# Late output pieces of a recurrent layer moved from VectorE to GpSimd

### What is the reference?

```python
def step(carry, xt):
    pc, ph = carry
    ph_shift = jnp.pad(ph, ((0, 0), (0, 0), (1, 0)))[:, :, :-1]
    s2s = einsum('oc,bch->boh', W1_prev, ph_shift) + einsum('oc,bch->boh', W1_cur, ph) + b1
    g = xt + s2s
    o, f, i = sigmoid(g[:, 0:bo]), sigmoid(g[:, bo:2*bo]), sigmoid(g[:, 2*bo:3*bo])
    gg = tanh(g[:, 3*bo:4*bo])
    nc = f * pc + i * gg
    nh = o * tanh(nc)
    return (nc, nh), nh
c0 = zeros((b, bo, h))
_, hs = lax.scan(step, (c0, c0), xs)       # 256 steps, one per column
x = x + moveaxis(hs, 0, -1)
```

### What does the change do?

The halving moves from the late piece into ScalarE's edge copy, the late piece becomes a plain add on GpSimd, and VectorE no longer does any of it. GpSimd goes through the chunks by itself: it waits until the whole image is loaded, for a chunk's edge values, and from the third chunk on for the store that frees the buffer; each piece waits until the one before it is complete. The schedule `late_at`, which placed the pieces in steps, goes.

```diff
--- before.py
+++ after.py
@@ -1115,14 +1115,6 @@
             two = [(slice(0, P), a, a + r) for a in range(live, HALF, r)]
             return two + [(HIGH, a, a + r) for a in range(max(live - HALF, 0), min(live, HALF) if n < 4 else HALF, r)]
 
-        def late_at(t):
-
-            n, i = t // CW - 1, t % CW
-            if t < 4 * EPOCH:
-                i = i - CW // 4 if n == 0 else i
-                i = i // 4 * 2 + i % 4 - 2 if i >= 0 and i % 4 > 1 else -1
-            return (n, late(n)[i]) if n >= 0 and 0 <= i < len(late(n)) else None
-
         def last_late(n):
             return sum(len(late(k)) for k in range(n + 1))
 
@@ -1273,7 +1265,7 @@
                     if c == 1:
                         act.wait_ge(shift_ready[c], done(c, t - 1))
                     for of, at in ((LOW, rows(t0) - 1), (HIGH, rows(t0))):
-                        ins = nc.scalar.copy(edge[of, t0:t], hid[of, t0 % RING:t0 % RING + BATCH, at])
+                        ins = nc.scalar.activation(edge[of, t0:t], hid[of, t0 % RING:t0 % RING + BATCH, at], ACT.Copy, scale=0.5)
                     ins.then_inc(edge_kept, 1)
                 if len(now) == 2:
                     gates(1, t, *now[1][1:])
@@ -1373,18 +1365,6 @@
                 if i == len(pieces(m)) - 1:
                     ins.then_inc(finished, 1)
 
-            def late_output(n, piece):
-
-                of, a, b = piece
-                lanes, t0 = of.stop - of.start, CW * n
-                dve.wait_ge(edge_kept, (n + 1) * CW // BATCH)
-                while parts_in.n < len(PARTS) - 1:
-                    dve.wait_ge(img_loaded[parts_in.n], 32)
-                    parts_in.next()
-                h = edge[of, t0:t0 + CW].rearrange("p (a t) -> p a t", a=1).broadcast_to([lanes, b - a, CW])
-                v.scalar_tensor_tensor(out=chunk[of, n % 2, a:b], in0=h, scalar=0.5, in1=cells[of, a:b, PAD + t0:PAD + t0 + CW],
-                                       op0=ALU.mult, op1=ALU.add).then_inc(filled, 1)
-
             parts_in = Count(0)
             for t in range(STEPS):
                 m, tau = t // BATCH, t % BATCH
@@ -1393,14 +1373,10 @@
                     new_cell(c, t, r0, r1)
                     if c == 0 and len(now) == 2 and m and tau < len(pieces(m - 1)):
                         output(m - 1, tau)
-                    if c == 1 and late_at(t):
-                        late_output(*late_at(t))
                     new_hidden(c, t, r0, r1)
                 if len(now) == 1:
                     if m and tau < len(pieces(m - 1)):
                         output(m - 1, tau)
-                    if late_at(t):
-                        late_output(*late_at(t))
             for c in range(2):
                 dve.wait_ge(shift_ready[c], done(1, STEPS - 1))
             for i in range(len(pieces(STEPS // BATCH - 1))):
@@ -1410,6 +1386,20 @@
         def _(pl):
             nc.gpsimd.memset(ones[:], 1.0).then_inc(cleared, 1)
             nc.gpsimd.memset(hid[:], 0.0).then_inc(cleared, 1)
+            for part in img_loaded:
+                pl.wait_ge(part, 32)
+            for n in range(CHUNKS):
+                if late(n):
+                    pl.wait_ge(edge_kept, (n + 1) * CW // BATCH)
+                    if n >= 2:
+                        pl.wait_ge(stored[n % 2], 32 * (n // 2))
+                for i, (of, a, b) in enumerate(late(n)):
+                    done_before = last_late(n) - len(late(n)) + i
+                    if done_before:
+                        pl.wait_ge(filled, done_before)
+                    lanes, t0 = of.stop - of.start, CW * n
+                    h = edge[of, t0:t0 + CW].rearrange("p (a t) -> p a t", a=1).broadcast_to([lanes, b - a, CW])
+                    nc.gpsimd.tensor_tensor(chunk[of, n % 2, a:b], h, cells[of, a:b, PAD + t0:PAD + t0 + CW], ALU.add).then_inc(filled, 1)
 
 
 def program(nc, x, const, out):
```

### What did one profiled run look like?

How to read it: one execution, slowest core, us unless ns; L and a number is a source line. 1 busy time by engine, 2 the same in 40 slices (tenths; PEclk the granted TensorE clock), 3 DMA queues, 4 the chain that set the end, 5 groups by cost and what they waited for, 6 DMA issues and landing times.

```text
span 1424.8 us, 18783 instructions; the slowest of 8 cores (1414.6 to 1424.8 us)
## 1 busy us (share of the span) xinstructions
PE 1039.3 (73%) x6472; PEld 707.7 (50%) x6472; DVE 828.0 (58%) x2632; ACT 667.2 (47%) x1926; POOL 44.1 (3%) x45
## 2 busy tenths in 40 slices
PE   0499996661879899995677666667888777777772
PEld 0233332341644343335666666667777666666661
DVE  4466333354644464333445665666877777887883
ACT  0143342403536633441333333336776776776773
POOL 0000000002420000000000000000000000000000
PEclk9999998665989999997999999999998998999995
DMA  9597594969922224447980303030300300301204
GB/s 195 112 248 190 122 300 91 266 154 160 203 65 61 58 59 97 104 98 135 201 152 1 60 1 60 1 60 1 60 2 1 60 1 11 50 1 25 36 1 59
DMA packets 241310, 126.88 MB, mean 89 GB/s; under 512 B 140128, under 2 KB 240032, under 8 KB 241184
## 3 DMA queue, kind: packets, MB, share of 16 engines
q1 hardware_dynamic: 230352, 119.62, 40.8%
q0 software_dynamic: 1408, 4.49, 1.2%
q10 hardware_dynamic: 9456, 1.57, 0.8%
HBM read 70.56 MB, written 50.59 MB: 85 GB/s over the span
## 4 chain that ended last, share of the span: by engine, by line
DVE 24%; ACT 13%; PE 11%; issue 4%; DMA 2%; SPq 0%; DVEq 0%
PE sums_ls L1226 8%; ACT gate_ls L1249 7%; DVE ig_ls L1326 5%; DVE hid_ls L1339 5%; DVE cell_ls L1329 5%; DVE fc_ls L1323 4%; ACT tc_ls L1261 4%; DVE chunk_ls L1371 2%; DMA img_ls<-x 2%; PE sums_ls L1201 1%; PE sums_ls L1211 1%; ACT hid_ls L1257 1%; DVE chunk_ls L1385 1%; ACT edge_ls L1276 1%; DVE cell_ls L1349 0%
## 5 line engine op out<-in xcount | busy, mean ns | idle before, releaser
L1226 PE MATMUL sums_ls<-hid_ls,wh 128*128 128x128 f32 (+3 forms) x1568 | 280.1, 303 | 197.8 <-ACT hid_ls L1257 104.2
L1226 PEld LDWEIGHTS sums_ls<-hid_ls,wh 128*128 128x128 f32 x1568 | 215.0, 199 | 255.4 <-DVE hid_ls L1339 137.0
L363 PE MATMUL cps_l<-xb_l,wf_l 128*64 128x512 f32 x744 | 334.5, 603 | 0.0
L1249 ACT ACTIVATE gate_ls<-sums_ls,bias 128x128 f32<-128x128 f32 (+27 forms) x784 | 224.7, 332 | 147.7 <-PE sums_ls L1226 140.7
L1201 PE MATMUL sums_ls<-img_ls,wx 128*128 128x128 f32 (+10 forms) x1344 | 213.7, 276 | 3.0 <-DMA img_ls<-x 3.0
L515 ACT ACTIVATE oc_l<-cps_l,nb_l 128x512 f32<-128x512 f32 x128 | 88.0, 687 | 232.9 <-PE cps_l L363 217.7
L1201 PEld LDWEIGHTS sums_ls<-img_ls,wx 128*128 128x128 f32 x1344 | 189.8, 198 | 3.2 <-DMA img_ls<-x 1.8
L1261 ACT ACTIVATE tc_ls<-cell_ls 64x77 f32<-64x77 f32 (+27 forms) x392 | 108.5, 277 | 165.7 <-DVE cell_ls L1329 165.7
L361 PE MATMUL cps_l<-xa,wf_l 128*64 128x512 f32 x384 | 178.8, 613 | 5.6 <-issue 5.1
L1339 DVE SCALAR_TENSOR_TENSOR hid_ls<-gate_ls,tc_ls 64x93 f32<-64x93 f32 (+27 forms) x512 | 120.6, 235 | 90.6 <-ACT tc_ls L1261 87.1
L691 DVE BATCH_NORM_STATS2 ost_l<-oc_l 128x6 f32<-128x512 f32 x128 | 82.1, 683 | 144.9 <-ACT oc_l L515 144.3
(11 more groups left out here) (165 smaller groups left out, 796.5 us busy)
## 6 DMA issues: line engine op xcount, KB each, us to landing
x<-oc_l SPq DMA_DIRECT2D x252, 128.0 KB, 2.4
out_dram<-chunk_ls SPq DMA_DIRECT2D x15, 1024.0 KB, 16.0
img_ls<-x SPq DMA_DIRECT2D x6, 2048.0 KB, 31.3
xa<-in_x_dram SPq DMA_DIRECT2D x32, 256.0 KB, 11.5
xa_l<-in_x_dram SPq DMA_DIRECT2D x32, 256.0 KB, 8.2
xa<-x SPq DMA_DIRECT2D x8, 1024.0 KB, 10.8
xh_md<-x SPq DMA_DIRECT2D x8, 1024.0 KB, 12.6
xa<-x SPq DMA_DIRECT2D x32, 256.0 KB, 10.0
```

Of the source, the lines that this page charges most:

```text
L363: ins = nc.tensor.matmul(cps[2 * C:P, b], wf[u][:, dw], copy_b[:, :, dw:dw + W], **f)
L1226: nc.tensor.matmul(sums[:, c, m % 2, k, 0:width(c, t), tau], tile(wh, k), hid[:, (t - 1) % RING, r0:r0 + width(c, t)], start=False, stop=T ...
L1249: nc.scalar.activation(gate[k][:, r0:r1], sums[:, c, t // BATCH % 2, k, 0:r1 - r0, t % BATCH], ACT.Tanh, bias=bias[:, k:k + 1]).then_inc(g ...
```

### What were the times without the change?

| what | value |
|---|---|
| time, median of 3 runs | 1431.84 us (1429.99 to 1433.66) |
| the profiled execution's own time | 1426.61 us |
| span of its slowest core | 1424.8 us |
| PE busy | 1039.3 us (73%) |
| DVE busy | 828.0 us (58%) |
| ACT busy | 667.2 us (47%) |
| POOL busy | 44.1 us (3%) |
| late pieces, L1385 on DVE | x44, 676/690/694 ns (min/median/max), first start 764.2 us, last 1304.3 us |
| edge copies, L1276 on ACT | x112, 178/188/194 ns |

### What was predicted before the run?

The prediction took the recurrence's strict TensorE, ScalarE, VectorE loop as the bound. Single-chain loss (8 to 30 us) plus net two-chain loss (10 to 17 us) made 18 to 47 us; it took 20 us, 1452 us, range 1424 to 1476 us.

### Did it help?

New time over old: 1.0284, so slower.

The changed kernel took 1472.99 us (median of 4 runs, 1470.4 to 1493.27; the run of 1493.27 us, as one of 1466.86 us among the experiments, had the cores of one die at a lower clock and is in no ratio), the kernel before in the same comparison 1430.91 us. The ratio is 1.0284, 95% interval 1.0255 to 1.0313. The profiled execution's span is 1470.5 us, against 1424.8 us before.

What follows compares the result with a forecast made beforehand.

Steps and rivals of the forecast that it cites:

- The hold-up itself: Recurrent stage: GpSimd's pieces hold up VectorE's operations, both reading two operands from SBUF; 18 to 47 us in all.
- The bounds of the loss: Recurrent stage, if a piece blocks VectorE for its length: 8 to 30 us for 24 single-chain pieces, 10 to 17 us for 20 two-chain.
- a one-chain piece: Single-chain part, VectorE waiting 0.92 us for gates: each GpSimd piece costs 0.34 to 1.26 us, 8 to 30 us for 24.
- The two-chain pieces: Two-chain part: each GpSimd piece costs 0.93 to 1.26 us, less 0.42 us saved; 10 to 17 us for 20.
- part of it will fall into waits that exist anyway, and I take 20 us: Recurrent stage: existing waits absorb part of the 18 to 47 us loss, leaving 20 us, 1452 us in all.
- 0.42 us a step, at most 8.4 us: Two-chain steps: without a late piece, second chain's cell start to hidden-state start takes 0.57 us, not 0.99 us; 20 pieces.
- The halved copy: ScalarE's edge copies: the halved ones replace equal copies, with no cost given.
- the 24 one-chain pieces were free on VectorE: Single-chain part: VectorE otherwise waits 0.92 us for the gates, so removing 24 pieces of 0.69 us frees nothing.

### Why the direction was right and two terms were off

The main cause of the 42 us: a GpSimd add that reads SBUF holds up the VectorE operations that stand on the loop of the recurrence (fc, ig, the cell, the hidden state), which all take both inputs from SBUF. While the eight adds of a chunk ran back to back for 10.76 us, fc, ig and the cell took 1.24, 1.32 and 1.29 us instead of 0.23 us each. With GpSimd kept busy at the same moments by fills that only write SBUF, the kernel took 1427.05 us, and with no late pieces at all 1427.57 us, against 1427.86 us before; with the adds it took 2.8% more. Compared step by step with the kernel before, over all eight cores, the 15 steps in which adds ran lost 35 us, the 18 or so later ones that ran for over a tenth of their time at TensorE's lower clock lost 7 us, and all others together nothing.

**The hold-up itself was forecast, and it is there.** The prediction expected GpSimd's pieces to hold VectorE for their length, although in the trace before the VectorE adds of an earlier layer kept their time beside GpSimd's: the 71 that started inside a GpSimd add took 0.67 us (median), the others 0.69 us. Those VectorE adds had one input in PSUM. It was right not to take them as evidence for a pair with both inputs in SBUF. That the place of the operand makes the difference fits the traces, but no run changed that alone. The Trainium skill, page "SBUF — State Buffer", section "Who interferes with whom", says that a VectorE instruction with two SBUF inputs contends with a GpSimd instruction that reads SBUF, not with one that only writes it, and that the second one blocks fully. The traces agree on both halves: 0.23 us beside a fill, up to 1.33 us beside an add.

**The bounds of the loss held for one chain, and for two they lacked the clock.** The prediction put a one-chain piece at 0.34 to 1.26 us, 8 to 30 us for 24. The stretch with these pieces grew from 279.8 to 301.8 us, 22 us or 0.92 us a piece. The two-chain pieces were put at 10 to 17 us net of the saving; the stretch grew from 410.0 to 430.2 us, 20 us. Gross, against the kernel without pieces (407.3 us), it is 22.9 us for 20, 1.14 us each. The two-chain steps in which adds ran lost 15.6 us, inside the 10 to 17 us; 5.3 us more were lost in the steps behind them at the lower clock, for which the prediction had no term. Its own bounds add up to 1432 + 47 = 1479 us, though its range ended at 1476 us.

**The step that was mis-sized first: "part of it will fall into waits that exist anyway, and I take 20 us".** Measured were 42 us in all, close to the upper bound of 47. The waits absorb little because the pieces are queued. GpSimd starts the next add as soon as the last is complete, so after one VectorE operation the next finds GpSimd reading again; one step that takes 2.5 us alone took 7.8 us (fc at 829.81 to fc at 837.62 us). When each add was made to wait for a step of its own, the kernel took 1455.0 us, 27 us over the kernel before instead of 42, and a one-chain piece cost 0.35 us, the add's 1.26 us less the 0.92 us that VectorE waits for the gates anyway, which the prediction gave as the lower bound. So that bound is the price of a piece that starts in VectorE's wait, and the price of a queued one is nearer the upper. With two chains the wait is only 0.33 us, and keeping the adds apart saved less: 0.9 us a piece instead of 1.14 us.

**The second term: "0.42 us a step, at most 8.4 us" saved by taking the two-chain pieces off VectorE.** With them gone, that stretch shrank by 2.7 us, 0.14 us a piece (1.8 us in the mean of all eight cores), and the whole kernel with the halved copies was no faster than before (ratio 0.9996, 0.998 to 1.0012). The 0.42 us was the delay of one operation of the second chain. As the trace reads, the step goes by the first chain, which waits for TensorE and ScalarE: in one step it was 3.02 us long with the late piece and 2.97 us without, and VectorE waited 0.17 us for gates instead. The local gap was read as if it were the length of the loop.

**Small terms.** The halved copy was called equal to the plain one. It took 200 ns instead of 188, and with this part alone changed the kernel took 1429.78 us, ratio 1.0016 (1.0005 to 1.0028). That the 24 one-chain pieces were free on VectorE was right: without any pieces that stretch took 280.3 us against 279.8 us.

**A term that the prediction did not have: TensorE's clock.** In the second chunk's burst TensorE did nothing of the recurrence for about 6 us, the granted clock of the next stretches was 0.50 and 0.52, the lower of its two levels, 1.2 GHz, and its four weight loads took 0.93 us instead of 0.52:

```profile
828.20:831.20 3.00, 1.84 (x14) 1.65 (x14) 2.95 (x4) 0.55 (x2) 2.83 (x3) 1.00 0.00 0
831.20:834.20 3.00, 0.00 (x0) 0.00 (x0) 2.63 (x3) 0.27 (x1) 2.84 (x3) 0.84 0.00 0
834.20:837.20 3.00, 0.78 (x3) 0.78 (x4) 2.16 (x2) 0.00 (x0) 2.84 (x3) 0.50 0.00 0
837.20:840.20 3.00, 2.17 (x12) 1.88 (x10) 1.94 (x5) 0.91 (x3) 1.70 (x2) 0.52 0.00 0
```

(Windows of the changed kernel, core 0: length, busy us of PE, PEld, DVE, ACT, POOL, then the granted clock, DMA share and GB/s.) From step 7 to step 247 the clock stood at its lower level for 26 us in the kernel before and for 94 us in the changed one (mean of the eight cores). The 7 us in the steps behind the adds are what the traces put to it; no run tried it by itself.

### What carries over to other kernels?

Moving an elementwise piece from VectorE to an idle GpSimd was no offload here, where VectorE's critical operations take two inputs from SBUF: the idle engine's add took up to 1.26 us out of VectorE's own time, for a piece that had cost VectorE 0.69 us and the kernel almost nothing. Look at where the operands of both sides lie before counting on overlap, since a VectorE operation with an input in PSUM, or a GpSimd operation that only writes, ran beside the other at full speed here. Two inputs are not the only case: a VectorE copy with one input, of an earlier layer, took 1.29 us instead of 0.18 us beside a GpSimd add. Price a removal by the step from start to start of the loop that paces, not by the gap that the removed operation leaves; and where GpSimd must read beside such a loop, don't let its instructions queue.

### What did the runs show of the hardware that was not expected?

- The two engines took turns, about one VectorE operation to one GpSimd add: eight adds took 10.76 us together, 1.35 us each, and in the first 8.2 us of them VectorE ended six operations: the live output (1.52 us), fc, ig and the cell (1.24 to 1.32 us each) and the two of the hidden state (2.34 us together). Each add itself grew little, from 1.27 us in the earlier layer to 1.28 us in the mean, so GpSimd, whose adds were queued, gave up nearly nothing.
- A hold shows in the profile as a longer VectorE operation, not as idle time before it: fc is listed with 0.58 us or 1.24 us instead of 0.23 us, and the table of waits names no releaser for it. A busy share that stays the same (57% against 58%) hides it; the mean of one operation, 274 ns against 246 ns for ig, is where it is seen.
- A VectorE operation with one input can be held too. A copy of 128x32, 0.18 us alone, took 1.29 us when it started 0.02 us after a GpSimd add of an earlier layer (the changed kernel, core 3, below; it is the middle one of the three copies in the second row), and another took 1.21 us in the kernel with the pieces kept apart (core 1). Batch-norm statistics of 128x512, also with one input, kept their 0.68 us beside such adds, 107 times in the changed kernel. What tells the two apart was not tried. VectorE and GpSimd alone, core 3:

```profile
365.35 0.38 DVE L659 COPY w2r_l<-w2raw_l 128x32 f32<-128x32 f32 x3
...
365.92 1.49 DVE L659 COPY w2r_l<-w2raw_l 128x32 f32<-128x32 f32 x3
366.00 1.26 POOL L297 TENSOR_TENSOR xa<-xa,xb_l 128x512 f32<-128x512 f32 x1 [7.59 <-ACT xb_l L499]
```

- ScalarE's scaled copy of 64x4 elements took 199 to 200 ns, the plain copy 188 ns.
